# Joint stage of a convolution chain: the next image's turned banks made between the y products

## What was changed

For every image but the first, turned bank f of the next image is made right after y product f of this one, by TensorE and in VectorE's order too. The fills get their new numbers (spot, turn_spot), the wait for a free bank looks up who reads the bank's holder, and the waits that counted in fills are rewritten to the same events.

```diff
@@ -805,7 +805,15 @@
 
         def spot(b, m, c):
 
-            return (FILLS * b + 8 + 2 * c + m if m < 2 else FILLS * b + 24 + c), (OUT * b + 2 * c + m if m < 2 else OUT * b + 16 + c)
+            late = FILLS * b + 24 + (2 * c if b + 1 < B else c)
+            return (FILLS * b + 8 + 2 * c + m if m < 2 else late), (OUT * b + 2 * c + m if m < 2 else OUT * b + 16 + c)
+
+        def turn_spot(b, f):
+
+            return FILLS * (b - 1) + 25 + 2 * f if b else f
+
+        holder = {turn_spot(b, f): (turned, 8 * b + f + 1) for b in range(B) for f in range(8)}
+        holder.update((fill, (read_out, o + 1)) for fill, o in (spot(b, m, c) for b in range(B) for m in range(3) for c in range(NCH)))
 
         with s.block() as block:
             @block.sync
@@ -862,7 +870,7 @@
 
                 def pack(b, p):
                     if b and p == 0:
-                        g.wait_ge(fills, FILLS * (b - 1) + 8)
+                        g.wait_ge(fills, turn_spot(b - 1, 7) + 1)
                         g.wait_ge(ts_done, 8 * b)
                     r = slice(8 * p, 8 * p + 8)
                     g.wait_ge(added, 4 * b + p + 1)
@@ -876,7 +884,7 @@
                     shift(S, N, p, n_done, s_done, 0)
                 for b in range(B):
                     if b:
-                        g.wait_ge(fills, FILLS * b)
+                        g.wait_ge(fills, spot(b - 1, 2, 7)[0] + 1)
                     for p in range(4):
                         shift(TS, TN, p, tn_done, ts_done, 4 * b)
                     if b + 1 < B:
@@ -917,7 +925,7 @@
                     if p == 0:
                         a.wait_ge(turned, 8 * (b + 1))
                         if b:
-                            a.wait_ge(fills, FILLS * b)
+                            a.wait_ge(fills, spot(b - 1, 2, 7)[0] + 1)
                             a.wait_ge(ts_done, 8 * b)
                     r = slice(8 * p, 8 * p + 8)
                     a.activation(TN[:, r, 1:H + 1], XT[:, r], ACT.Identity,
@@ -989,13 +997,13 @@
                     assert ch.n == 8
 
                 def turn(b, f):
-                    v.wait_ge(fills, FILLS * b + f + 1)
+                    v.wait_ge(fills, turn_spot(b, f) + 1)
                     if b and f == 0:
                         v.wait_ge(tn_done, 4 * b)
                         v.wait_ge(t_sent, 16 * b)
                     q, half = f // 2, 16 * (f % 2)
                     to = XT[:].rearrange("p jt (j q) -> p q j jt", q=4)[:, q, half:half + 16]
-                    v.tensor_copy(to, ps[(FILLS * b + f) % NB][:].rearrange("p (j jt) -> p j jt", j=16)).then_inc(turned, 1)
+                    v.tensor_copy(to, ps[turn_spot(b, f) % NB][:].rearrange("p (j jt) -> p j jt", j=16)).then_inc(turned, 1)
 
                 def count(b, m, c):
                     v.wait_ge(read_out, spot(b, m, c)[1] + 1)
@@ -1004,9 +1012,9 @@
                 for p in range(4):
                     prepare(0, p)
                 settle(0)
+                for f in range(8):
+                    turn(0, f)
                 for b in range(B):
-                    for f in range(8):
-                        turn(b, f)
                     for c in range(NCH):
                         count(b, 0, c)
                         if c >= 4 and b + 1 < B:
@@ -1015,6 +1023,8 @@
                         settle(b + 1)
                     for c in range(NCH):
                         count(b, 2, c)
+                        if b + 1 < B:
+                            turn(b + 1, c)
 
             @block.tensor
             def _(pe):
@@ -1032,14 +1042,10 @@
 
                 def free(fill):
                     if fill >= NB:
-                        b, f = divmod(fill - NB, FILLS)
-                        if f < 8:
-                            pe.wait_ge(turned, 8 * b + f + 1)
-                        else:
-                            pe.wait_ge(read_out, OUT * b + f - 8 + 1)
+                        pe.wait_ge(*holder[fill - NB])
 
                 def turn(b, f):
-                    fill = FILLS * b + f
+                    fill = turn_spot(b, f)
                     if f < 2:
                         pe.wait_ge(packed, 4 * b + 2 * f + 2)
                     free(fill)
```

## The program it belongs to

```python
x = x + _L0_conv_ref(_gn(x), ...)
x = x + _L1_conv_ref(_gn(x), ...)      # this sum, per image, opens the joint stage
x = x + _L2_conv_ref(_gn(x), ...)      # in it:
#   out_standard = conv2d(x, conv_w, conv_b, padding=1)
#   offset_x = offset_branch(x, offx_dw_w, ...)   # begins with a depthwise 3 x 3 convolution
#   offset_y = offset_branch(x, offy_dw_w, ...)   # the same
#   offset_branch: h = conv2d(x, dw_w, dw_b); h = relu(batchnorm(h)); conv2d(h, pw_w, pw_b)
x = x + _L3_conv_ref(_gn(x), ...)
```

## The kernel as it stood

| what | value |
|---|---|
| time, median of 3 runs | 4106.99 us (4104.31 to 4108.35) |
| profiled execution, its time | 4101.67 us |
| its span in the profile | 4100.0 us |
| TensorE busy (PE) over the span | 3531.0 us, 86% |
| VectorE (DVE) / ScalarE (ACT) / GpSimd (POOL) busy | 64% / 55% / 45% |
| first turned bank, last y product of the joint stage | start at 813.4 us and at 1374.5 us |
| PE busy, 1027.00 to 1098.00 (71.00 us) | 70.29 us at full granted clock |
| DMA share, same stretch | 0.64 |

### Its profile

How to read it: one execution, slowest core, us unless ns; L and a number is a source line. 1 busy time by engine, 2 the same in 40 slices (tenths; PEclk the granted TensorE clock), 3 DMA queues, 4 the chain that set the end, 5 groups by cost and what they waited for, 6 DMA issues and landing times. The chain is left out here.

```text
span 4100.0 us, 149507 instructions
## 1 busy us (share of the span) xinstructions
PE 3531.0 (86%) x64719; PEld 2196.5 (54%) x64719; DVE 2631.6 (64%) x4231; ACT 2252.8 (55%) x2886; POOL 1856.9 (45%) x1721
## 2 busy tenths in 40 slices
PE   6843539699999775499999999999999999999889
PEld 5733435433333221266667666666676666666523
DVE  4503636534444344578878778788787787887775
ACT  5610104434343343277777777777777777777633
POOL 0031214434343122256556556565565565655644
PEclk9966659899999887699999999999999999999989
DMA  4296639665755376213122222131222211311276
GB/s 106 62 173 154 190 93 208 167 225 181 229 198 206 160 254 196 58 39 86 52 68 62 61 75 61 37 90 49 72 59 57 77 58 42 86 53 49 99 245 188
DMA packets 399202, 473.99 MB, mean 116 GB/s; under 512 B 51384, under 2 KB 329656, under 8 KB 383964
## 3 DMA queue, kind: packets, MB, share of 16 engines
q1 hardware_dynamic: 381832, 443.95, 37.7%
q0 software_dynamic: 5376, 16.78, 1.3%
q10 hardware_dynamic: 11392, 4.34, 0.6%
HBM read 267.03 MB, written 197.92 MB: 113 GB/s over the span
## 5 line engine op out<-in xcount | busy, mean ns | idle before, releaser
L1653 POOL TENSOR_SCALAR df_t<-df_t 128x1024 f32<-128x1024 f32 x1024 | 1065.7, 1041 | 893.3 <-ACT df_t L1707 893.2
L1707 ACT ACTIVATE df_t<-df_a 128x1024 f32<-128x1024 f32 x1024 | 1048.1, 1024 | 651.0 <-PE df_a L1798 651.0
L1727 DVE TENSOR_SCALAR df_t<-df_d 128x1024 f32<-128x1024 f32 x1024 | 1247.1, 1218 | 116.3 <-PE df_d L1798 115.9
L1850 PE MATMUL df_o<-df_t,df_zs 128*32 128x128 f32 x36864 | 1221.2, 276 | 0.7 <-DVE df_u L1745 0.7
L1850 PEld LDWEIGHTS df_o<-df_t,df_zs 128*32 128x32 f32 x36864 | 945.8, 110 | 321.8 <-issue 191.0
L1831 PE MATMUL df_z<-df_wz,df_x 32*128 32x288 f32 x4096 | 775.3, 454 | 6.1 <-POOL df_x L1673 5.8
L1713 ACT ACTIVATE df_zs<-df_z 128x576 f32<-128x576 f32 x1024 | 661.7, 646 | 7.6 <-PE df_z L1831 7.6
L1733 DVE TENSOR_SCALAR df_t<-df_s 128x512 f32<-128x512 f32 x512 | 353.9, 691 | 259.1 <-PE df_s L1798 258.8
L1798 PE MATMUL df_d<-df_ix,net_sel 7*128 7x512 bf16 (+1 forms) x2048 | 485.8, 380 | 0.0
L1798 PE MATMUL df_a<-df_ix,net_sel 7*128 7x512 bf16 (+1 forms) x2048 | 398.3, 386 | 0.6 <-DVE df_zt L1760 0.6
L1831 PEld LDWEIGHTS df_z<-df_wz,df_x 32*128 32x128 f32 x4096 | 307.6, 183 | 11.3 <-POOL df_x L1673 6.7
(11 more groups left out here) (254 smaller groups left out, 5112.6 us busy)
## 6 DMA issues: line engine op xcount, KB each, us to landing
fw_x<-in_x SPq DMA_DIRECT2D x32, 512.0 KB, 6.5
iv_x<-in_x SPq DMA_DIRECT2D x64, 256.0 KB, 4.6
x<-iv_x POOLq DMA_DIRECT2D x64, 256.0 KB, 4.9
gc_x<-x SPq DMA_DIRECT2D x64, 256.0 KB, 8.1
y<-gc_o SPq DMA_DIRECT2D x32, 512.0 KB, 4.5
md_y<-y SPq DMA_DIRECT2D x16, 1024.0 KB, 9.1
md_x<-x SPq DMA_DIRECT2D x64, 256.0 KB, 9.9
x<-md_x SPq DMA_DIRECT2D x8, 2048.0 KB, 13.4
```

Of the source, the lines that this page charges most:

```text
L1653: g.tensor_scalar(t, t, 1.0, 0.0, ALU.min, ALU.max).then_inc(clipped, 1)
L1707: act.activation(t, ps_a[:], ACT.Relu).then_inc(a_read, 1)
L1727: v.tensor_scalar(t, ps_d[:], 0.0, 1.0, ALU.max, ALU.min).then_inc(d_read, 1)
L1850: mm = pe.matmul(ps_o[32 * q:32 * q + 32, 0:P], Zs[:, n % 2, q, 32 * k:32 * k + 32], T[:, n % 2, slot(k), P * q:P * q + P], start=(start a ...
```

## Measured

Slower: a run takes 1.4% more time than it did.

| | time, median | profiled span | joint stage, first turned bank to last y product |
|---|---|---|---|
| before | 4107.67 us (4104.31 to 4111.0, 4 runs) | 4100.0 us | 813.4 to 1374.5 = 561.1 us |
| after | 4165.39 us (4156.71 to 4170.62, 4 runs) | 4155.0 us | 813.5 to 1431.9 = 618.4 us |

The changed kernel is slower: ratio 1.0138, 95% interval 1.0119 to 1.0158. In the two profiled executions the joint stage grew by 57.3 us and the whole span by 55.0 us, so the loss lies in this stage; the medians are 57.7 us apart.

The account below looks back on a forecast made before the run. TensorE was taken to set the joint stage's pace; six images at 7.8 us of pack waits less 0.7 given back (43), plus 1 for the first image, were put at about 42 us: 4148 us, range 4122 to 4163.

Parts of the forecast that it names:

- The direction and the chain: Joint stage: slower by over 0.2% (chance 0.84), through late loads, first branch_x store, ScalarE's normalise, GpSimd's shifts and pack.
- TensorE sets the pace in this stage: Joint stage: eight turned banks cost TensorE 7.06 us an image, product banks follow every 2.58 us; no work removed.
- the loads go out about 6 us later against the products: SyncE: seven turned banks of 0.88 us ahead of the last y product delay the next loads 6 us.
- ScalarE's wait for the store grows by as much: ScalarE's output buffer: its 4.71 us idle for the first branch_x store grows by the loads' 6 us.
- the packs as they stood: GpSimd's four pack copies, at their old times, would make TensorE wait 1 to 2 us at the turned banks.
- with the lateness: Packs 6 us later: TensorE waits 7 us at the first turned bank, 0.8 at the second, 7.8 in all.
- the means product gives back 0.7 us an image: Means product finds its operand ready, saving an estimated 0.7 of 1.2 us each, part of 8.4 over seven images.
- The addition: Sum over the joint stage: six images x (7.8 - 0.7) = 43, first image 1, given as about 42 us.
- the first image's 1: Joint stage, first image: its products wait for no store, so it was put at only 1 us.
- The way to the other side: ScalarE and stores absorb the 6 us, GpSimd packs in time, only the means wait goes: about 4102 us.
- the lateness costs only through the pack: Forecast for turned banks behind y products 4 to 7: hardly any wait for the pack, 4103 to 4115 us.

Follow-up runs that it names:

- the second filled run: Changed kernel plus three idle 384-column product banks (5.8 us) before the first turned bank in images 1 to 6, read by nobody; 4152.84 us, ratio 1.0106.

## Afterwards

### Why the prediction missed: the wait as forecast, the clock left out

The change makes each turned bank of the next image right after a y product. I forecast 4148 us, range 4122 to 4163; it is 4165.39 us, outside. The direction and the chain held, the size was too small by 17 us (41 forecast, 57.7 measured). The step that failed is a term put at nothing: that TensorE works at full speed right after each wait. Its clock was at half there, which cost 10.5 to 12.8 us.

The main cause of the loss: with seven turned banks ahead of an image's last y product, that product and its store come 6 us later, and SyncE sends the next loads only behind it. The first store of the next image queues behind those loads, ScalarE waits 10.6 to 12.2 us for its output buffer where it had waited 4.1 to 5.9, and the shifts and the pack on GpSimd come late. TensorE then stands idle 46.7 us for the pack, and works at half clock behind each long wait, up to 12.8 us more. Sending the loads two stores earlier, with the new order otherwise kept, brought the time back to 4111.48 us against 4108.28 for the kernel before (ratio on record 0.9999, 0.9984 to 1.0013); the same move in the kernel before gave 4111.95 us.

Step by step:

- That TensorE sets the pace in this stage and no work is removed: held. In the kernel before it was busy 426.28 of 428.00 us from 884 to 1312; afterwards 432.07 of 478.00 from 884 to 1362.
- That the loads go out about 6 us later against the products: held. They led ScalarE's first read of the next image by 8.2 us before and by 2.3 us after.
- That ScalarE's wait for the store grows by as much, 4.71 + 6: held, and a little more: 10.55 to 12.17 us in six images against 4.13 to 5.87 before, 6.6 more in the mean. The Trainium skill, page "DMA: Bandwidth & Descriptors", section "Queues, rings and completion order", says that an engine of the transfer takes the descriptors of one ring in order. By that rule, the trace agrees: the first branch_x store of image 3 was issued at 1071.52 behind the loads and x2, and ScalarE's buffer came free only at 1086.59, 15 us on. The store took as long in the kernel before (16.3 us) and with the loads sent early (14.3 us), so what the change moved is the time of its issue.
- That the packs as they stood would cost TensorE 1 to 2 us an image, without any lateness: nearly held. With the loads sent early it waited 6.1 us in seven images, 0.9 each.
- That with the lateness TensorE would wait 7.0 us for the first turned bank and 0.8 more for the second, 7.8 in six images: the sum nearly held, partly by luck, as the first wait was longer and the second missing. It waited 6.9 to 8.5, 45.9 us in six images (7.65 each), all at the first turned bank. At the second nothing was left to wait for, since the slow clock had stretched the y product between them; with the clock at full it would have been 0.2 us (packs done at 1107.88, the bank due 3.43 us behind the first, at 1107.67).
- That the means product gives back 0.7 us an image, 4.2 in the six images of the sum: too much. It and the variances product gave back 3.0 us (3.8 us of waits before, 0.8 after).
- The addition: six times 7.8 - 0.7 is 43, and the first image's 1 makes 44, where the forecast says about 42 and its time, 4148, stands for 41. The slip is 3 of the 17 us; with 44 the forecast would have been 4151 us, and 4165.39 would still lie above the stated range.
- What the sum lacked altogether: the clock. It priced each wait by its length and let the work behind it run at full speed. From first to second turned bank it took 4.96 to 6.40 us, where a stretch at full clock with the packs long done takes 3.43, 12.8 us over six images (10.5 against the 3.82 us of a stretch at full clock right behind a short wait). That term, the 1.2 us of the means product and the 3 us of the addition are the miss, less 1 us by which the waits were overrated; about 1 us stays open. With TensorE's wait filled with 5.8 us of idle products an image, waits and filling were together as long as before (46.3 us), the clock stayed at 1.00 in nearly all windows, and the joint stage fell from 618.4 to 608.9 us.
- The way to the other side, that ScalarE and the stores absorb the 6 us: didn't happen, as ScalarE was already waiting for the store before the change; there was no slack in that chain to absorb it.

One step of mine after the result failed as well. I held that the lateness costs only through the pack. With the turned banks moved behind the last four y products TensorE never waited for the pack, yet the kernel took 4133.9 us; with late loads alone in the old order it took 4136.59 us. Both times TensorE waited 21.8 or 21.9 us, over seven images, for the statistics that feed the means product (2.3 us in the kernel before), and lost some 8 us more to the low clock behind these waits. Late loads alone are thus about 28 us of the 57; the early demand for the pack makes it the whole. What is not taken apart further is how the waits for pack and statistics would share the loss if only one of the two chains were late; it wasn't tried.

### What to carry to other kernels

When work is moved up in one engine's order, look at what it pushes back: here it was the last product of a block, and a transfer queue that sends its loads only behind that product's store. If an engine already waits at the far end of that queue, look for the delay to arrive in full: here loads sent 6 us later made ScalarE's wait 6.6 us longer. And price a wait of TensorE by its length plus the work behind it at the lower clock, by rows at either clock; here that was 10.5 to 12.8 us on top of 45.9.

### What was not expected of the hardware

- The granted clock was at half (1.2 GHz) behind each of the six waits of 6.9 to 8.5 us and full again 3 to 6 us of work later; the stretch behind took 1.5 to 3.0 us more than 3.43 each time, not the same for waits of nearly the same length (7.22 us: 1.5; 7.94 us: 3.0).
- Shorter waits cost clock too. In the run with the turned banks moved back, TensorE's waits were 3.9 us at most, and the windows of three images show it (us, busy, count, granted clock, DMA share, GB/s):

```profile
964.00:1043.00 79.00, 75.87 (x696) 0.98 0.60 196
1043.00:1123.00 80.00, 76.44 (x699) 0.98 0.64 201
1123.00:1203.00 80.00, 76.05 (x696) 0.98 0.65 200
```

In the kernel before, with waits of 1.3 us at most, the same windows show 1.00.
- The length of a wait did not decide it alone. Behind a wait of 2.69 us in the run with the turned banks moved back the clock stayed at 1.00; in the second filled run it fell to half behind one of 2.02 us, while one of 2.46 us left it at full. Why is not known:

```profile
1342.38 1.47 PE L1054 MATMUL md_c<-md_xp,net_eye 128*32 128x512 f32 x8 [2.02 <-POOL md_xp L877]
1343.60 1.06 PE L1071 MATMUL md_c<-md_ts,early_LY 128*32 128x512 f32 x1
...
1347.53 1.04 PE L1054 MATMUL md_c<-md_xp,net_eye 128*32 128x512 f32 x8
```

- Idle work in a wait made the stage shorter: with 34.8 us of products that nobody reads it took 9.5 us less, by one profiled execution of either kernel.
